# Contracting the row maxima of an attention over 64 instead of 128 rows

### What is the reference?

```python
q, k, v = (split_heads(q), split_heads(k), split_heads(v))      # b h n 64
dots = jnp.einsum('bhid,bhjd->bhij', q, k) * scale
attn = jax.nn.softmax(dots, axis=-1)
out = jnp.einsum('bhij,bhjd->bhid', attn, v)
out = out.transpose(0, 2, 1, 3).reshape(b, m, heads * dim_head)
return out @ Wout
```

### Which lines change?

The products of the `max` and the `tail` chunks read rows 0 to 63 of both operands alone: the high half of the query against the high half of the key. The product of the query's low half is no longer part of the maxima. The tiles, the transfers that fill them, the scores and the order of work are the same.

```diff
@@ -1265,12 +1265,12 @@
                     _, _, t, c = chunk
                     if t == 0 and c == 0:
                         pe.wait_ge(arranged, MAIN_PARTS * 16 * (g + 1))
-                    last = summed(bank[:, :], [(q_both[g % SETS][:, t * P:t * P + P],
-                                                k_high[g % SETS][:, c * HALF:c * HALF + HALF])])
+                    last = summed(bank[:, :], [(q_both[g % SETS][0:DH, t * P:t * P + P],
+                                                k_high[g % SETS][0:DH, c * HALF:c * HALF + HALF])])
                 elif kind == "tail":
                     for i, t in enumerate(MAX_TAILS[chunk[2]]):
-                        last = summed(bank[:, i * C:i * C + C], [(q_both[g % SETS][:, t * P:t * P + P],
-                                                                  k_high[g % SETS][:, N:KEYS])])
+                        last = summed(bank[:, i * C:i * C + C], [(q_both[g % SETS][0:DH, t * P:t * P + P],
+                                                                  k_high[g % SETS][0:DH, N:KEYS])])
```

### What did one profiled run look like?

The page is one execution under the profiler, slowest core; times in us unless marked ns, Lnnn a source line. Parts: engine busy times, 40 slices in busy tenths (PEclk is TensorE's granted clock), DMA queues, the critical chain, the costliest instruction groups (busy, mean ns, idle before and its releaser), DMA issues. The chain is left out here.

```text
span 2081.6 us, 63335 instructions
## 1 busy us (share of the span) xinstructions
PE 1981.8 (95%) x25468; PEld 1357.5 (65%) x25468; DVE 1518.9 (73%) x2951; ACT 1526.2 (73%) x2006; POOL 1442.0 (69%) x818
## 2 busy tenths in 40 slices
PE   4999999999999999999999999999999998599997
PEld 1566666667666666676666666776666666467775
DVE  8777777776777777777877777777777774745554
ACT  3688888885887887858888888678888886156664
POOL 3688888883888888838888888568888886023332
PEclk8999999999999999999999999999999999799999
DMA  5222222223222222223222222222222221371110
GB/s 190 52 64 56 56 63 63 56 50 90 60 56 56 56 55 56 59 66 76 63 59 55 56 56 55 59 65 65 61 56 55 56 55 32 98 308 39 43 48 25
DMA packets 129585, 140.02 MB, mean 67 GB/s; under 512 B 45569, under 2 KB 94389, under 8 KB 128149
## 3 DMA queue, kind: packets, MB, share of 16 engines
q1 hardware_dynamic: 125557, 126.58, 23.5%
q0 software_dynamic: 3744, 9.39, 1.5%
HBM read 55.15 MB, written 26.15 MB: 39 GB/s over the span
## 5 line engine op out<-in xcount | busy, mean ns | idle before, releaser
L783 POOL TENSOR_TENSOR probs_split<-probs,probs_split 128x1024 f16<-128x1024 f32 x576 | 1220.9, 2132 | 256.3 <-ACT probs_split L890 247.3
L883 ACT ACTIVATE probs<-score 128x1024 f32<-128x1024 f32 (+1 forms) x640 | 655.5, 1024 | 303.6 <-PE score L1240 295.5
L1077 DVE TENSOR_REDUCE max_parts<-aux 128x1 f32<-128x512 f32 x1024 | 683.0, 688 | 80.2 <-PE aux L1240 72.4
L890 ACT ACTIVATE probs_split<-score 128x1024 f16<-128x1024 f32 (+1 forms) x640 | 653.9, 1022 | 0.0
L1352 PE MATMUL acc<-values,probs_split 128*128 128x65 f16 x5120 | 554.4, 192 | 6.6 <-POOL probs_split L783 6.5
L1357 PE MATMUL acc<-values,probs_split 128*128 128x64 f16 x4608 | 518.6, 194 | 0.0
L1356 PE MATMUL acc<-values,probs_split 128*128 128x65 f16 x4608 | 518.6, 193 | 0.0
L1352 PEld LDWEIGHTS acc<-values,probs_split 128*128 128x128 f16 x5120 | 463.3, 98 | 66.8 <-POOL probs_split L783 10.2
L1240 PE MATMUL score<-q_max,k_low 65*128 65x512 f16 (+1 forms) x1280 | 486.9, 380 | 0.0
L1240 PE MATMUL score<-q_both,k_high 128*128 128x512 f16 (+1 forms) x1280 | 484.3, 378 | 0.4 <-ACT probs_split L890 0.3
L1240 PE MATMUL aux<-k_high,q_both 128*128 128x512 f16 (+1 forms) x1536 | 458.5, 333 | 19.6 <-DVE max_parts L1077 7.7
(11 more groups left out here) (182 smaller groups left out, 2219.9 us busy)
## 6 DMA issues: line engine op xcount, KB each, us to landing
k_high<-raw SPq DMA_DIRECT2D x128, 147.2 KB, 2.5
q_both<-raw SPq DMA_DIRECT2D x128, 128.0 KB, 2.5
piece_in<-in_L_ffn_W SPq DMA_DIRECT2D x64, 256.0 KB, 3.2
halves<-piece_out SPq DMA_DIRECT2D x128, 128.0 KB, 2.4
k_low<-raw SPq DMA_DIRECT2D x64, 147.2 KB, 2.4
q_max<-raw SPq DMA_DIRECT2D x64, 128.0 KB, 2.5
w<-halves SPq DMA_DIRECT2D x16, 512.0 KB, 7.0
w<-halves SPq DMA_DIRECT2D x8, 1024.0 KB, 10.3
```

Source lines behind the costliest of these rows:

```text
L783: nc.gpsimd.tensor_tensor(out=low[0:r, :], in0=prob(h, j)[0:r, :], in1=high[0:r, :], op=ALU.subtract)\
L883: nc.scalar.activation(prob(h, j)[0:r, :], score[j % 2][0:r, :], ACT.Exp, scale=SCALE)\
L890: nc.scalar.activation(halves(h, j)[0][0:r, :], score[j % 2][0:r, :], ACT.Exp, scale=SCALE)\
L1077: nc.vector.tensor_reduce(max_parts[g % 2][:, t, c:c + 1], bank[:, :], AX.X, ALU.max)\
```

### How long did it take before?

| | |
|---|---|
| time, median of 2 runs | 2085.49 us (2083.65 to 2087.33) |
| span of the profiled execution | 2081.6 us |
| TensorE products (PE) | 1981.8 us busy, 95%, 25468 instructions |
| TensorE weight loads (PEld) | 1357.5 us, 65% |
| VectorE (DVE) | 1518.9 us, 73% |
| ScalarE (ACT) | 1526.2 us, 73% |
| GpSimd (POOL) | 1442.0 us, 69% |
| mean granted TensorE clock | 0.983 |

### What did the forecast say?

TensorE was taken to bound the kernel. To 2,085 us came 82 ns at each of some 2,400 changes, 197 us, with nothing saved by the shorter contraction: 2,282 us, range 2,080 to 2,480 us.

### Did it help?

New time over old: 1.1069, so slower.

| | before | after |
|---|---|---|
| time, median | 2085.49 us | 2307.36 us (2307.32 to 2307.39, 2 runs) |
| ratio | 1 | 1.1069 (95% interval 1.1051 to 1.1087) |
| span of the profiled execution | 2081.6 us | 2305.6 us |
| PE busy | 1981.8 us | 2215.7 us (96%) |
| PEld busy | 1357.5 us | 1309.0 us (57%) |

A forecast was written before the change was run, and what follows sets the result against it.

The forecast's parts named there:

- the term that came out small: Emptying the array between half-array and whole-array products: 82 ns at each of some 2,400 changes, 197 us in all.
- TensorE is the limit: Between 700 and 800 us TensorE is busy 99.66 of 100 us; what it gains is added to the time nearly in full.
- the shorter contraction saves nothing: Halved contraction in maxima and tails: 512-column products take 380 ns over 65 rows, 378 to 384 ns over 128; no gain.
- the stretches count, not the products: About 1,200 islands of maxima and tails between 65- or 128-row products in 64 heads, so some 2,400 changes to pay.
- a cost by product: Follow-up rival: each 64-row product costs 0.144 us more, however placed; 2,159 us with only the tails changed; no chance given.
- the array empties, and costs half of the hidden tail at a change: Where half-array and whole-array products meet, TensorE drains: 82 ns at a change, 197 us, giving 2,282 us.
- The full tail at both ends: Upper case: 164 ns on entering and leaving each of 1,200 islands, 394 us, or about 2,480 us.
- The other side: Rival: 64-row products run as part of the whole array, nothing drains, time stays at 2,085 us; chance of same 0.40.

### Why was the prediction right, and the term that came out small?

**The cause.** The change made the products that find each query's largest score contract over 64 rows instead of 128, in between products over 65 or 128 rows. TensorE loses 93 to 103 ns each time it goes from a product over more than 64 rows to one over 64, and each time it goes back, unless it has just stood waiting. The changed products stand in 1,188 stretches of the attention's loop, each of one to three such products in a row, so there are 2,376 such changes; 221.9 us over 2,376 is 93 ns. With 65 rows instead of 64 in the same products the kernel took 2088.59 us, against 2307.36 us with 64 and 2085.49 us with 128.

**That TensorE is the limit, so that what is added to it is added to the time,** held nearly. It was busy for all of 700 to 800 us after the change, at a granted clock of 1.00 as before, so the clock is no part of it. But the loop had small waits that took some of the new time: when every product of the maxima was issued twice in both kernels, and the waits were gone, the loop over 64 rows was 250.2 us longer than the one over 128, while the single products show 221.5 us. Some 29 us were hidden in this way. The prediction said "nearly in full" and had no term for it.

**That the shorter contraction saves nothing** held. Products over 512 columns lasted 384 ns with 128 rows and 391 ns with 64. The Trainium skill, "TensorE: Matmul & The Clock Gate", section "Why this matters for your kernels", says that a single product over 32 rows takes as long as one over 128; for 64 rows the trace agrees within 7 ns.

**That the stretches count, not the products,** held. With 64 rows only in the products with the last 154 keys (512 products, nearly all in 189 stretches of the loop) the kernel took 2116.43 us, 31 us more than before; a cost by product would have made it 74 us. With each 512-column product of the maxima issued twice in a row over 64 rows, the second one added 222 ns, not 412.

**That the array empties, and costs half of the hidden tail at a change: the size was off.** The hidden tail is 380 ns of duration less 216 ns of distance, 164 ns. The prediction took half of it, 82 ns, for each of some 2,400 changes. Measured are 94 ns on the way in and 93 to 103 ns on the way out, and 9 to 14 ns more on the first product behind. With the waits gone this is 105 ns for each change (250.2 us over 2,376); in the kernel as changed it is 93 ns net. The half was a guess: it was low by an eighth against the net figure and by a fifth against the other, and the waits that the prediction left out brought its total closer. That 2,282 us came so near to 2307.36 us is in part luck. The full tail at both ends was not paid.

The Trainium skill, "TensorEngine Tiling (Array Packing)", section "Tiling Modes", says that a change of the tiling mode drains TensorE. The timeline agrees that each change costs time (0.31 and 0.32 us between starts instead of 0.22). That a 64-row product runs in a mode of its own is argued from this; no trace names a mode. Three readings bear on what passes in the lost time:

- It passes before the weight load begins. Without a change a load starts 2 ns behind the start of the product before; at a change it starts 309 ns behind a 65-row product over 512 columns, and its own product 4 ns later.
- It doesn't depend on how long the load lasts. Behind a single 64-row product a load of 96 columns (123 ns) starts 314 ns after it and one of 128 columns (98 ns) 315 ns.
- It is gone where TensorE has just waited. With two of these chunks issued back to back in 301 places, many had to wait behind a 128-row product for VectorE to free their bank. Their load then started 52 to 55 ns after VectorE's end, over 64 rows (181 places) as over 128 rows (186 places).

So the load isn't the cause, and neither is a fixed charge on the changed product. The emptying that the prediction named fits all three, if the products under way must get on far enough first and do so during a wait; no trace shows the array itself. The load has only the small term. The product behind one whose load starts so late comes 226 ns after it instead of 215, and 253 ns with a load of 96 columns; the kernel before has the same 226 ns in 53 places where a maximum had waited, without any change of rows. Why the emptying takes some 93 ns and not the full 164 ns stays open.

**The other side,** that a 64-row product runs as part of the whole array like a 65-row one and costs nothing, was given 4 chances in 10 and did not come true. The rows before the change couldn't exclude it, as they held no such neighbours in the loop. The boundary lies between 64 and 65 rows, as the two kernels that differ in one row show (2307.36 and 2088.59 us).

### What carries over to other kernels?

Contracting over 65 or 64 rows instead of 128 saved TensorE no time for a product here, and at 64 rows, between products over more, it cost some 0.2 us for each stretch of such products, here 10.7% of the kernel. Where the operands allow it, fill the contraction to over 64 rows (here 65 sufficed), or keep 64-row products together; but weigh the latter against the buffers, since issuing them in pairs cost 80 us here, with waits for free banks. A change that stood behind a wait of TensorE cost nothing. In the timeline look at the distance between starts: the change showed there, while the durations moved by 7 ns and no idle time of TensorE appeared.

### What did the runs show of the hardware?

- The cost of a change hardly depends on what stands beside it. The way in costs 94 ns behind a product over 512 columns (219 to 313 ns) and 95 ns behind one over 64 columns (32 to 127 ns); the way out costs 93 ns behind a product over 154 columns (66 to 159 ns) and 101 to 103 ns behind a single one over 512 (218 to 319 and 216 to 319 ns), but 93 ns behind the second of two such (215 to 308 ns).
- The second product of a 64-row stretch starts 8 to 11 ns late (226 instead of 218 ns, 76 instead of 66 ns), and the first one behind the stretch holds up its follower by 11 ns (226 instead of 215 ns), or by 38 ns with a load of 96 columns (253 instead of 215 ns). These small terms belong to a weight load that starts only 4 ns before its product: the kernel before shows 226 ns too, in 53 places behind waits. They are also why the way out costs 101 to 103 ns behind a single product and 93 ns behind the second of two.
- A weight load of 96 columns lasts 123 ns, one of 128 columns 98 ns.
- Behind a wait for a bank a change costs nothing: the load follows VectorE's end by 52 to 55 ns over 64 rows as over 128 rows (181 and 186 places).
